# Attention scores of two slots together and probabilities times V in threes, with all tasks placed anew

## The chip, the core and the metric

The kernel runs on one core of a Trainium2 chip. The core has five engines with instruction streams of their own: PE (TensorE: matmuls and transposes, which write to PSUM), DVE (VectorE), ACT (ScalarE), POOL (GpSimd, no access to PSUM) and SP (SyncE, here for DMAs only). They wait for each other on semaphores. PSUM has eight banks of 128 partitions by 512 f32. The metric is device time in microseconds (us); times below are us unless marked ns.

## The reference

8192 tokens (64 rows of 128) go through an embedding and one transformer layer, all f32, width 192:

```python
h = tok(...)                    # x = turns[ids]; einsum of powers 0..4 of x with poly_coeffs, + pos; layernorm
q1, k1, v1 = _qkv(x, W_qkv1)    # x = layernorm(h); 12 heads of 16
q2, k2, _  = _qkv(x, W_qkv2)
attn1 = softmax(q1 @ k1.T * scale); attn2 = softmax(q2 @ k2.T * scale)      # 128 x 128 in each row of tokens
out = (attn1 - lam * attn2) @ v1            # lam per head; then rms norm, W_proj, b_proj
h = h + out
h = h + ffn(layernorm(h))       # 4 experts, hidden 768, gelu; each token goes to the one with the largest gate
```

## The kernel before

**Groups and steps.** Two rows (256 tokens) are a group; 32 groups. The first phase is a software pipeline written out without loops: steps -4 to 36, each of 12 slots. In step s each engine does its tasks of the groups s+4 to s-5: a plan per engine (`PE_PLAN`, `ACT_PLAN`, `DVE_PLAN`, `POOL_PLAN`) gives each task a slot and an offset, so `"F2": (3, 3)` is done in slot 3 of step s for group s+3. Inside a slot the order of the code holds. Each engine is in order, so a task that waits holds all behind it.

**A group's way.** POOL gathers the embedding rows (`gather`) and makes powers (`PW`); PE transposes them (`F1`) and multiplies (`F2`); DVE adds positions and takes statistics (`E1`, `st1`, `ag1`, `E2`); POOL finishes h (`R1`, `H0`); again statistics (`st2`, `ag2`, POOL `R2`); ACT normalises (`xh0`, `xh1`), POOL makes the low f16 part (`XL`); PE transposes (`F3`, copied by ACT as `xT`) and projects Q and K (`F4`, `F5`, `F6`, with ACT `qkh` and DVE `qkl` as high and low part) and V (`Va`, `Vb`, ACT `v`, POOL `VL` = V times lam). SP writes Q and K to DRAM and reads them back stacked by head pair.

**Attention.** Two softmaxes of 12 heads are 24 heads a row, six chunks of 4 heads; the two rows of a group make 12 chunks, one for each slot. In slot k: PE computes the scores of a chunk into `s_bank[k % 2]` (line 779); DVE takes their maxima (line 1165); two transposes (`NM0`, `NM1`), an ACT copy (`nmT`) and a DMA put the negated maxima into a 49th row of Q; 11 slots after the scores PE computes them again transposed, with the maximum subtracted, into `t_bank` (line 785); ACT takes the exponential (line 926) into one of 4 `probs` buffers; 2 slots later PE multiplies with V (line 803) into `o_bank`, three chunks to a bank; ACT copies (`o0` to `o3`), PE transposes back (`KO0` to `KO3`), DVE divides (`c0` to `c3`, `m0`, `m1`) and subtracts (`oo0`, `oo1`). Score and transposed matmuls of one slot use different halves of PE's rows and are issued alternately.

**After it.** ACT sums squares (`sq`) and rounds (`oh`), POOL the low part (`SO`) and `rms`; PE transposes and projects (`KT`, `KPa`, `KPb`); DVE adds (`h1`), norms again (`st3`, `ag3`, POOL `R3`, DVE `xn3`, ACT `x3h`, POOL `X3L`); PE transposes (`KG`) and computes the gate (`GL`); DVE picks the expert (`g1` to `g3`), PE ranks the tokens (`RK`), DVE finds each token's row (`r1`, `r2`), POOL scatters the rows to the experts' lists (`scatter`).

**PSUM.** Two score banks, one `t_bank`, one `o_bank`, four `misc` banks. `BANK_OF` gives each PE task a misc bank; `claim` makes it wait until the last user of that bank was read (`READ_BY`).

**The second phase** loops over 35 tiles of 256 rows of one expert each, with four banks for the hidden layer and two for the output.

**DVE's slot** is: some short tasks, the slot's maxima, the other tasks.

## Time and profile before

| | us |
|---|---|
| median of 3 runs | 1041.79 (1040.57 to 1050.79) |
| the profiled execution | 1046.02, of which 1044.3 is the span from the first to the last instruction |

| engine | busy, share of the span |
|---|---|
| PE matmuls | 890.7 (85%) |
| PE weight loads (overlap the matmuls) | 617.0 (59%) |
| DVE | 743.9 (71%) |
| ACT | 652.1 (62%) |
| POOL | 595.9 (57%) |

A busy time leaves out gaps between instructions that wait for nobody else. Ends of matmuls are modelled. In a row of the timeline or of the waits, what stands in brackets is how long the engine sat idle before the instruction, and what ended that ("issue": nothing that the profile shows). A chain of one engine's starts tells more of its own work than its busy time.

### The profile page before, as it was taken

How to read it: one execution, taken by the hardware profiler on the slowest of the kernel's cores; microseconds unless marked ns; L12 is line 12 of the kernel's file. 1: busy time of each engine (PE TensorE's matmuls, PEld its weight loads, DVE VectorE, ACT ScalarE, POOL GpSimd, SP SyncE). 2: the span in 40 equal slices, each digit the busy share in tenths (PEclk: the TensorE clock that was granted, in tenths of full speed). 3: DMA queues.
4: the chain of work that ended last, by engine and by line, in shares of the span. 5: the costliest groups of instructions: out<-in, count | busy, mean ns of one | idle time of the engine just before them, and what ended most of it. 6: DMA issues, size and time to landing. Idle time of an engine off the chain costs nothing.

```text
span 1044.3 us, 35413 instructions
## 1 busy us (share of the span) xinstructions
PE 890.7 (85%) x11931; PEld 617.0 (59%) x11932; DVE 743.9 (71%) x2085; ACT 652.1 (62%) x1409; POOL 595.9 (57%) x1055
## 2 busy tenths in 40 slices
PE   1669999989899999899899999986519999999995
PEld 0435566555565566556555666554317787887784
DVE  2456888887888788788888888865365666666663
ACT  0316778777787688678777887865535445444441
POOL 5553677787788677687778777532431233223322
PEclk9757999999999899899999999978558999999998
DMA  3373656656575557565667675546332222222220
GB/s 80 60 93 89 121 101 115 136 103 116 107 142 110 103 111 142 103 111 104 139 119 117 119 137 113 121 89 165 97 126 90 77 93 89 77 89 93 86 78 9
DMA packets 157317, 108.85 MB, mean 104 GB/s; under 512 B 17652, under 2 KB 146790, under 8 KB 157174
## 3 DMA queue, kind: packets, MB, share of 16 engines
q1 hardware_dynamic: 141554, 79.94, 40.2%
q0 software_dynamic: 9504, 19.68, 5.7%
q10 hardware_dynamic: 6116, 7.36, 2.5%
q8 instruction: 86, 1.41, 0.7%
q14 instruction: 57, 0.47, 0.2%
HBM read 59.91 MB, written 47.20 MB: 103 GB/s over the span
## 4 chain that ended last, share of the span: by engine, by line
PE 70%; DVE 11%; issue 7%; POOL 3%; DMA 3%; ACT 3%; ACTq 0%; SPq 0%; DVEq 0%; POOLq 0%
PE s_bank L779 10%; PE o_bank L803 9%; PE misc L708 7%; PE s_bank L844 6%; PE misc L672 6%; PE o_bank L856 5%; PE misc L856 5%; PE misc L664 5%; PE misc L724 4%; DVE nm L1165 4%; PE t_bank L844 3%; PE misc L844 3%; PE misc L694 2%; DVE bst L1134 2%; PE t_bank L785 2%
## 5 line engine op out<-in xcount | busy, mean ns | idle before, releaser
L926 ACT ACTIVATE probs<-t_bank 128x512 f32<-128x512 f32 x384 | 228.0, 594 | 129.3 <-PE t_bank L785 122.6
L1165 DVE TENSOR_REDUCE nm<-s_bank 128x4 f16<-128x512 f32 x384 | 260.4, 678 | 66.9 <-PE s_bank L779 62.9
L779 PE MATMUL s_bank<-Ks_all,Qs_all 48*128 48x128 f16 x1536 | 155.6, 224 | 48.0 <-DVE nm L1165 19.2
L626 POOL DMA_INDIRECT out_dram<-xn,tokens x70 | 72.8, 1040 | 188.2 <-DVE xn L1402 177.5
L785 PE MATMUL t_bank<-Qs_all,Ks_all 49*128 49x128 f16 x1536 | 165.6, 226 | 6.5 <-DMA Qs_all<-nmT 5.2
L779 PEld LDWEIGHTS s_bank<-Ks_all,Qs_all 48*128 48x128 f16 x1536 | 93.0, 96 | 116.8 <-issue 66.1
L708 PE MATMUL misc<-xT,wqkv 128*128 128x256 f16 x960 | 148.2, 291 | 8.9 <-DVE qkl L1283 6.3
L708 PEld LDWEIGHTS misc<-xT,wqkv 128*128 128x128 f16 x960 | 83.8, 102 | 54.6 <-issue 28.8
L785 PEld LDWEIGHTS t_bank<-Qs_all,Ks_all 49*128 49x128 f16 x1536 | 92.5, 96 | 9.3 <-DMA Qs_all<-nmT 5.4
L867 ACT ACTIVATE xT<-misc 128x768 f16<-128x768 f16 x50 | 40.6, 811 | 86.6 <-PE misc L664 62.1
L576 POOL DMA_INDIRECT turn<-in_L_tok_turns_dram,idx x64 | 65.1, 1017 | 34.6 <-POOL idx L571 24.9
L803 PE MATMUL o_bank<-probs,Vl 128*17 128x128 f32 x1536 | 82.8, 289 | 0.1
L803 PE MATMUL o_bank<-probs,Vx 128*17 128x128 f32 x1536 | 82.2, 287 | 0.0
L1384 DVE CAST Qs_all<-probs 128x512 f16<-128x512 f32 x105 | 46.6, 443 | 48.7 <-ACT probs L1037 48.6
L867 ACT ACTIVATE qkh<-misc 128x512 f16<-128x512 f32 x96 | 57.2, 595 | 32.5 <-PE misc L708 32.5
L552 POOL DMA_INDIRECT routed<-row,slot_i x64 | 65.8, 1028 | 20.1 <-issue 17.7
L1386 DVE TENSOR_TENSOR Qs_all<-probs,Qs_all 128x512 f16<-128x512 f32 x105 | 73.0, 695 | 3.6
L1283 DVE TENSOR_TENSOR qkl<-misc,qkh 128x512 f16<-128x512 f32 x96 | 65.2, 680 | 14.6 <-ACT qkh L867 14.5
L724 PE MATMUL misc<-ident,ot 128*128 128x128 f32 x384 | 68.9, 290 | 2.4 <-DVE o L1258 1.4
L867 ACT ACTIVATE oT<-misc 128x768 f16<-128x768 f16 x49 | 39.6, 808 | 43.7 <-PE misc L664 43.7
L867 ACT ACTIVATE ot<-o_bank 128x384 f32<-128x384 f32 x128 | 61.6, 481 | 3.0 <-PE o_bank L803 3.0
L856 PE MATMUL o_bank<-Ks_all,Qs_all 128*128 x648 | 57.9, 247 | 0.0
(192 smaller groups left out, 1984.8 us busy)
## 6 DMA issues: line engine op xcount, KB each, us to landing
Qs_all<-qk_dram SPq DMA_DIRECT2D x192, 96.0 KB
Ks_all<-qk_dram SPq DMA_DIRECT2D x192, 96.0 KB
row<-routed SPq DMA_DIRECT2D x35, 400.0 KB, 3.1
qk_dram<-qkh SPq DMA_DIRECT2D x32, 256.0 KB
qk_dram<-qkl SPq DMA_DIRECT2D x32, 256.0 KB
qk_dram<-qkh SPq DMA_DIRECT2D x32, 128.0 KB
qk_dram<-qkl SPq DMA_DIRECT2D x32, 128.0 KB
hb<-in_L_ffn_W_dram ACTq DMA_DIRECT2D x1, 2304.0 KB, 22.0
```

Of the source, the lines that this page charges most:

```text
L626: pool.indirect_dma_start(out=out.rearrange("b s d -> (b s) d"), out_offset=bass.IndirectOffsetOnAxis(ap=tokens[:, c, j:j + 1], axis=0), i ...
L708: mm = pe.matmul(m[:, half * GT:half * GT + GT], wqkv[:, r, part, t * P:t * P + P], xT[:, k, :], start=i == 0, stop=i == len(TERMS) - 1)
L724: mm = pe.transpose(m[:, c * P:c * P + P], ot[w % 2][:, c * P:c * P + P], ident[:, :])
L779: mm = pe.matmul(s_bank[k % 2][:, i * P:i * P + P], Qs[at.par(off)][rows, p, n], Ks[at.par(off)][rows, p, n], start=True, stop=True)
L785: mm = pe.matmul(t_bank[k_t % TBANKS][:, i * P:i * P + P], Ks[at.par(off_t)][rows, p, n], Qs[at.par(off_t)][rows, p, n], start=True, stop= ...
L803: mm = pe.matmul(o_bank[w % OBANKS][32 * j:32 * j + HD + 1, (cc % 3) * P:(cc % 3) * P + P], (Vx if w % 2 == 0 else Vl)[c][:, b, head, :], ...
L844: mm = pe.matmul(bank_[:, (t - 2 * k) * GT:(t - 2 * k + 1) * GT], w1f[:, bass.ds(at_w, P)], xe[at.par(0, 2)][:, ck, :], start=i == 0, stop ...
L856: mm = pe.matmul(y_bank[c][:, j * D:j * D + D], hid[:, c, x, k, j * P:j * P + P], w2f[:, bass.ds(e_down * (2 * HT * D) + (w * HT + k) * D, ...
L867: nc.scalar.activation(dst, src, ACT.Copy).then_inc(done, 1)
L926: nc.scalar.activation(probs[k % 4][:, :], t_bank[k % TBANKS][:, :], ACT.Exp, scale=SCALE)\
L1165: V.tensor_reduce(nm[at.par(off)][:, b, k % 2, 4 * (cc // 2):4 * (cc // 2) + 4], s_bank[k % 2][:, :].rearrange("n (i m) -> n i m", i=4), A ...
L1386: V.tensor_tensor(hid[:, c, 1, 2 * k:2 * k + 2, :], g, hid[:, c, 0, 2 * k:2 * k + 2, :], ALU.subtract).then_inc(S["hl_set"], 1)
```

## The change

- The step of PE goes by pairs of slots. A pair has the scores of two chunks (into both score banks), then the transposed scores of two chunks (into two `t_bank`s), each alternating between the halves of PE's rows, then at most one block of V products, then the pair's tasks (`F2` ahead of the V block).
- The V products of three chunks (a whole `o_bank`) are issued together, in four places of a step (`PV_PLAN`); `probs` has 6 buffers for 4.
- DVE goes by pairs too: first maxima, short tasks of the first slot, second maxima, then the rest of both slots.
- The transposed scores come 12 slots behind the scores (11 before).
- `misc` has three banks for four. NM0, RK, NM1 and GL write to spare columns of a bank that F1, F2, F3 and KP use, and each of the two readers waits for both writers.
- Nearly all tasks have new slots, on all engines. `VL` also waits for V products of two groups earlier.
- PE's wait for DVE's preparation moves from the start of step 1 to the first V block. The banks of the second phase get other names.

```diff
-TBANKS, OBANKS = 1, 1
-LAG_S, LAG_T, LAG_PV = 6, 17, 19
+LAG_S, LAG_T = 6, 18
+PROBS = 6
...
-PE_PLAN = {"F5b": (0, 1), "F1": (0, 3), "NM0": (1, -1), "F6a": (1, 1), "RK": (1, -5), "F6b": (2, 1), "KO1": (2, -2),
-           "KT": (3, -3), "F2": (3, 3), "KO2": (5, -2), "KG": (5, -4), "KPa": (5, -3), "Va": (6, 1),
-           "KPb": (6, -3), "F3": (7, 2), "NM1": (8, -1), "Vb": (8, 1), "KO3": (9, -2), "GL": (9, -4), "F4a": (9, 2),
-           "F4b": (10, 2), "KO0": (10, -1), "F5a": (11, 2)}
-ACT_PLAN = {"xT": (8, 2), "qkh0": (10, 2), "qkh1": (1, 1), "qkh2": (3, 1), "nmT0": (1, -1), "nmT1": (8, -1), "o0": (9, -1),
-            "o1": (0, -2), "o2": (3, -2), "o3": (6, -2), "powersT": (1, 3), "oT": (4, -3), "v": (8, 1),
-            "sq0": (7, -2), "sq1": (0, -3), "oh": (1, -3), "x3h": (2, -4), "gT": (6, -4), "xh0": (2, 2),
...
+PV_PLAN = {0: (10, -1), 1: (0, -2), 2: (4, -2), 3: (6, -2)}
+PE_PLAN = {"F1": (0, 3), "NM0": (1, -1), "KO0": (1, -2), "KO1": (2, -2), "F6a": (2, 1), "F6b": (2, 1), "Va": (3, 1), "Vb": (3, 1),
+           "F2": (4, 3), "RK": (4, -5), "KT": (5, -3), "KO2": (6, -2), "KG": (6, -4), "F3": (7, 2), "NM1": (7, -1),
+           "KO3": (8, -2), "KPa": (8, -3), "KPb": (8, -3), "GL": (9, -4), "F4a": (9, 2), "F4b": (9, 2), "F5a": (10, 2),
+           "F5b": (11, 2)}
+ACT_PLAN = {"xT": (8, 2), "qkh0": (10, 2), "qkh1": (0, 1), "qkh2": (3, 1), "nmT0": (1, -1), "nmT1": (8, -1), "o0": (11, -1),
+            "o1": (1, -2), "o2": (5, -2), "o3": (7, -2), "powersT": (1, 3), "oT": (6, -3), "v": (5, 1),
+            "sq0": (9, -2), "sq1": (11, -2), "oh": (0, -3), "x3h": (3, -4), "gT": (7, -4), "xh0": (2, 2),
-DVE_PLAN = {"m0": (5, -2), "m1": (10, -2), "oo0": (6, -2), "oo1": (11, -2), "st1": (5, 3), "ag1": (6, 3),
-            "ag2": (11, 3), "ag3": (10, -3), "qkl0": (0, 1), "qkl1": (1, 1), "qkl2": (4, 1), "c0": (11, -1),
-            "c1": (3, -2), "c2": (8, -2), "c3": (9, -2), "E1": (4, 3), "E2": (6, 3), "st2": (10, 3), "h1": (7, -3),
-            "st3": (9, -3), "xn3": (1, -4), "g1": (9, -4), "g2": (10, -4), "g3": (11, -4), "r1": (2, -5),
-            "r2": (3, -5)}
-POOL_PLAN = {"SO": (1, -3), "VL": (9, 1), "rms": (1, -3), "scatter": (4, -5), "R2": (11, 3), "XL": (5, 2), "R1": (5, 3),
-             "gather": (7, 4), "R3": (0, -4), "H0": (8, 3), "PW": (9, 4), "X3L": (2, -4)}
+DVE_PLAN = {"m0": (3, -2), "m1": (8, -2), "oo0": (5, -2), "oo1": (10, -2), "st1": (6, 3), "ag1": (7, 3),
+            "ag2": (11, 3), "ag3": (10, -3), "qkl0": (11, 2), "qkl1": (0, 1), "qkl2": (4, 1), "c0": (1, -2),
+            "c1": (3, -2), "c2": (7, -2), "c3": (8, -2), "E1": (5, 3), "E2": (7, 3), "st2": (10, 3), "h1": (9, -3),
+            "st3": (9, -3), "xn3": (2, -4), "g1": (10, -4), "g2": (0, -5), "g3": (1, -5), "r1": (5, -5),
+            "r2": (6, -5)}
+POOL_PLAN = {"SO": (1, -3), "VL": (0, 0), "rms": (1, -3), "scatter": (7, -5), "R2": (11, 3), "XL": (5, 2), "R1": (7, 3),
+             "gather": (2, 4), "R3": (10, -3), "H0": (8, 3), "PW": (10, 4), "X3L": (4, -4)}
-MISC = 4
-BANK_OF = {"F1": 1, "NM0": 3, "NM1": 3, "F6": 0, "RK": 1, "KT": 2, "KO1": 3, "F2": 1, "KO2": 2, "KG": 0, "KP": 3, "V": 1,
-           "F3": 0, "KO3": 2, "GL": 3, "F4": 0, "F5": 2, "KO0": 3}
+MISC = 3
+BANK_OF = {"F1": 2, "NM0": 2, "KO0": 1, "KO1": 2, "F6": 0, "V": 1, "RK": 2, "F2": 2, "KT": 0, "KO2": 1, "KG": 2, "NM1": 0,
+           "F3": 0, "KO3": 1, "KP": 2, "GL": 2, "F4": 1, "F5": 0}
+ASIDE = GB * D
+BESIDE = {"NM0": "F1", "RK": "F2", "NM1": "F3", "GL": "KP"}
...
+        def both_there(eng, at, name, sem_, mul, add):
+
+            off = PE_PLAN[name][1]
+            if at.active(off):
+                ge(eng, sem_, at.val(off, mul, add))
...
+                    ge(pool, S["pv_done"], at.val(off, NCH, -2 * NCH))
...
+            def active(at, base):
+                return at.active(PE_PLAN[base if base in PE_PLAN else base + "a"][1])
             def claim(at, name):
+                base = base_name(name)
+                bank_ = misc[BANK_OF[base]]
+                place = bank_[:, ASIDE:] if base in BESIDE else bank_
+                if name.endswith("b") or (base in BESIDE and active(at, BESIDE[base])):
+                    return place
                 n = PE_TASKS.index(name)
-                if name.endswith("b"):
-                    return misc[BANK_OF[base_name(name)]]
                 order = [(at, t) for t in PE_TASKS[:n]][::-1] + [(at.before(), t) for t in PE_TASKS[::-1]]
                 for at_, t in order:
-                    if BANK_OF[base_name(t)] == BANK_OF[base_name(name)] and at_.active(PE_PLAN[t][1]):
-                        sem_name, per, nth = READ_BY[base_name(t)]
+                    last_ = base_name(t)
+                    if BANK_OF[last_] == BANK_OF[base] and at_.active(PE_PLAN[t][1]):
+                        sem_name, per, nth = READ_BY[last_]
                         ge(pe, S[sem_name], at_.val(PE_PLAN[t][1], per, nth))
-                        break
-                return misc[BANK_OF[base_name(name)]]
+                        if last_ not in BESIDE:
+                            break
+                return place
...
+                for slot in range(0, SLOTS, 2):
...
+                    if at.active(off):
+                        ge(pe, S["s_used"], at.val(off, NCH, k))
+                        for i in range(4):
+                            for a in range(2):
+                                rows, p, n = head_of(k + a, i, HD * 3)
+                                mm = pe.matmul(s_bank[a][:, i * P:i * P + P], Qs[at.par(off)][rows, p, n],
+                                               Ks[at.par(off)][rows, p, n], start=True, stop=True)
+                                if i == 3:
+                                    mm.then_inc(S["s_ready"], 1)
+                    off, k = chunk_of(slot, LAG_T)
...
+                        if k % CH == 0:
+                            ge(pe, nm_in[k // CH][at.par(off)], at.turned(off, 32))
+                        ge(pe, S["p_ready"], at.val(off, NCH, k))
+                        for i in range(4):
+                            for a in range(2):
+                                rows, p, n = head_of(k + a, i, HD * 3 + 1)
+                                mm = pe.matmul(t_bank[a][:, i * P:i * P + P], Ks[at.par(off)][rows, p, n],
+                                               Qs[at.par(off)][rows, p, n], start=True, stop=True)
+                                if i == 3:
+                                    mm.then_inc(S["t_ready"], 1)
+                    if PE_PLAN["F2"][0] == slot:
+                        task(at, "F2")
+                    for w in range(4):
+                        if PV_PLAN[w][0] == slot and at.active(PV_PLAN[w][1]):
+                            weighted(at, w, PV_PLAN[w][1])
...
+                        if slot <= PE_PLAN[name][0] < slot + 2 and name != "F2":
...
+            def weighted(at, w, off):
+                c, b = at.par(off), w // 2
+                if w == 0:
+                    if at.const + off == 0:
+                        pe.wait_ge(S["setup_dve"], 1)
+                    ge(pe, S["v_set"], at.val(off, 1, 1))
+                if w % 2 == 1:
+                    ge(pe, S["vl_set"], at.val(off, GB, b + 1))
+                ge(pe, S["o_set"], at.val(off, 4, w))
+                for k in range(3 * w, 3 * w + 3):
+                    ge(pe, S["p_ready"], at.val(off, NCH, k + 1))
+                    for j in range(4):
+                        head = (4 * (k % CH) + j) % HEADS
+                        mm = pe.matmul(o_bank[32 * j:32 * j + HD + 1, (k % 3) * P:(k % 3) * P + P],
+                                       (Vx if w % 2 == 0 else Vl)[c][:, b, head, :], probs[k % PROBS][:, j * P:j * P + P],
+                                       start=True, stop=True)
+                    mm.then_inc(S["pv_done"], 1)
...
-                        ge(act, S["pv_done"], at.val(off, NCH, k - 3))
-                        nc.scalar.activation(probs[k % 4][:, :], t_bank[k % TBANKS][:, :], ACT.Exp, scale=SCALE)\
+                        ge(act, S["pv_done"], at.val(off, NCH, k + 1 - PROBS))
+                        nc.scalar.activation(probs[k % PROBS][:, :], t_bank[k % 2][:, :], ACT.Exp, scale=SCALE)\
...
-                for slot in range(SLOTS):
-                    slot_step(at, slot)
+                for slot in range(0, SLOTS, 2):
+                    maxima(at, slot)
+                    begin(at, slot)
+                    maxima(at, slot + 1)
+                    finish(at, slot)
+                    begin(at, slot + 1)
+                    finish(at, slot + 1)
```

## Rows read from the trace of the kernel before

**Rows 1.** Busy times by stretch: length, engines (instructions), granted clock, DMA share, GB/s.

```profile
178.69:675.07 496.38, 455.90 (x7063) 295.98 (x7061) 413.67 (x1264) 389.28 (x863) 375.55 (x699) 0.98 0.63 118
304.24:323.96 19.72, 18.72 (x295) 12.17 (x293) 17.09 (x54) 16.09 (x37) 16.04 (x31) 1.00 0.68 124
323.96:348.31 24.35, 21.30 (x296) 13.15 (x295) 17.58 (x55) 16.29 (x37) 16.10 (x31) 0.86 0.49 101
340.00:342.00 2.00, 1.86 (x20) 1.11 (x21) 1.03 (x3) 0.60 (x1) 1.52 (x7) 0.50 1.24 135
```

**Rows 2.** Timeline of DVE: start, duration, operation; first and last of 25.

```profile
178.69 0.15 DVE L1240 TENSOR_REDUCE taken<-taken 128x4 f16<-128x12 f16 x1
...
675.07 0.15 DVE L1240 TENSOR_REDUCE taken<-taken 128x4 f16<-128x12 f16 x1
```

**Rows 3.** Waits of DVE, 178.69 to 675.07: sum, count, longest.

```profile
DVE nm L1165 <- PE s_bank L779: 37.5, 39, 1.4
```

**Rows 4.** Waits of PE, the same stretch.

```profile
PE s_bank L779 <- DVE nm L1165: 14.6, 27, 1.2
PE s_bank L779 <- issue: 11.2, 9, 2.4
```

**Rows 5.** Timeline of POOL, one step from R2 to R2.

```profile
300.32 0.19 POOL L496 TENSOR_SCALAR rs<-mv 128x2 f32<-128x2 f32 x1
...
303.54 0.58 POOL L507 TENSOR_TENSOR os<-oo,os 128x128 f16<-128x128 f32 x1 [0.69 <-ACT os L867]
...
307.00 1.10 POOL L552 DMA_INDIRECT routed<-row,slot_i  x1 [0.17 <-issue]
...
310.67 0.30 POOL L489 TENSOR_SCALAR rs<-mv 128x2 f32<-128x2 f32 x1 [0.21 <-DVE mv L1139]
...
312.75 1.08 POOL L576 DMA_INDIRECT turn<-in_L_tok_turns_dram,idx  x1 [0.83 <-POOL idx L571]
...
318.06 0.98 POOL L532 TENSOR_TENSOR Vl<-Vx,lam 128x192 f32<-128x192 f32 x2
...
320.05 0.19 POOL L496 TENSOR_SCALAR rs<-mv 128x2 f32<-128x2 f32 x1
```

**Rows 6.** Timeline of PE, a slot's work and a late matmul.

```profile
303.45 0.41 PE L803 MATMUL o_bank<-probs,Vx 128*17 128x128 f32 x8
303.79 0.72 PE L708 MATMUL misc<-xT,wqkv 128*128 128x256 f16 x5
304.35 0.49 PE L724 MATMUL misc<-ident,ot 128*128 128x128 f32 x3
304.77 0.23 PE L779 MATMUL s_bank<-Ks_all,Qs_all 48*128 48x128 f16 x1
...
304.95 0.22 PE L779 MATMUL s_bank<-Ks_all,Qs_all 48*128 48x128 f16 x1
...
305.10 0.41 PE L803 MATMUL o_bank<-probs,Vx 128*17 128x128 f32 x8
...
340.13 0.26 PE L779 MATMUL s_bank<-Ks_all,Qs_all 48*128 48x128 f16 x1 [2.27 <-issue]
```

**Rows 7.** Costliest groups: busy time, mean ns, idle before and its cause.

```profile
L1165 DVE TENSOR_REDUCE nm<-s_bank 128x4 f16<-128x512 f32 x384 | 260.4, 678 | 66.9 <-PE s_bank L779 62.9 <-issue 1.1
...
L803 PE MATMUL o_bank<-probs,Vl 128*17 128x128 f32 x1536 | 82.8, 289 | 0.1
...
L1324 DVE SCALAR_TENSOR_TENSOR e<-emb,mv,gamma 128x192 f32<-128x192 f32 x64 | 23.6, 410 | 0.4 <-DVE mv L1139 0.3
```

**Rows 8.** Timeline of POOL, an early step of the fill.

```profile
32.94 0.19 POOL L571 COPY idx<-ids 128x2 int32<-128x2 int32 x1
...
35.77 0.83 POOL L590 TENSOR_TENSOR e<-e,rs 128x384 f32<-128x384 f32 x1
```

**Rows 9.** Durations of one line (least, median, most ns).

```profile
L507 POOL TENSOR_TENSOR os<-oo,os x24: 427/429/580, 199.1 to 673.9; 128x128 f16<-128x128 f32 x24
```

More of the change, by code:

```diff
@@ L234, in build @@
         nmT = sb("nmT", [VH, GT], F16)
-        probs = [sb(f"probs{c}", [P, 512], F32) for c in range(4)]
+        probs = [sb(f"probs{c}", [P, 512], F32) for c in range(PROBS)]
         ot = [sb(f"ot{c}", [P, 3 * P], F32) for c in range(2)]
@@ L294, in build @@
         s_bank = [bank(f"s_bank{c}") for c in range(2)]
-        t_bank = [bank(f"t_bank{c}") for c in range(TBANKS)]
-        o_bank = [bank(f"o_bank{c}") for c in range(OBANKS)]
+        t_bank = [bank(f"t_bank{c}") for c in range(2)]
+        o_bank = bank("o_bank")
         misc = [bank(f"misc{c}") for c in range(MISC)]
-        u_bank, y_bank = s_bank + t_bank + misc[2:3], o_bank + misc[3:4]
+        u_bank, y_bank = s_bank + t_bank, [o_bank, misc[2]]
         qk_dram = nc.dram_tensor("qk_dram", [3, 2, QK, GT], F16, kind="Internal").ap()
@@ L950, in step @@
                         ge(act, S["f3_ready"], at.val(off, 1, 1))
+                        both_there(act, at, "NM1", S["nm_ready"], 2, 2)
                         ge(act, S["v_ready"], at.val(off, 1, 0))
@@ L1148, in step @@
                     prepare(at)
-                for slot in range(SLOTS):
-                    slot_step(at, slot)
-                    if at.it is None and (at.const, slot) == (NG + 2, 5):
+                for slot in range(0, SLOTS, 2):
[5 more added lines that the diff above has]
+                    finish(at, slot + 1)
+                    if (at.const, slot) == (NG + 2, 4):
                         expert_weights(0, 1)
-                    if at.it is None and (at.const, slot) == (NG + 3, 5):
+                    if (at.const, slot) == (NG + 3, 4):
                         expert_weights(2, 3)
@@ L1167, in maxima, with begin @@
                                     AX.X, ALU.max, negate=True).then_inc(S["s_used"], 1)
-            def slot_step(at, slot):
-                E = EXPERTS
+            E = EXPERTS
+            def begin(at, slot):
                 def due(name):
@@ L1246, in slot_step, with finish, due @@
                                   token_no[:, bass.ds(at.val(off, GB, 0), GB)].unsqueeze(2)).then_inc(S["id_set"], 1)
-                maxima(at, slot)
+            def finish(at, slot):
+                def due(name):
+                    return DVE_PLAN[name][0] == slot and at.active(DVE_PLAN[name][1])
                 for w in range(4):
@@ L1259, in slot_step @@
                                 .then_inc(S["o1_set"], 1)
+                for b in range(GB):
+                    if due(f"m{b}"):
+                        off = DVE_PLAN[f"m{b}"][1]
+                        o = misc[BANK_OF[f"KO{2 * b + 1}"]][:, 0:3 * P].rearrange("n (h r) -> n h r", r=32)
+                        ge(dve, S["rc2_set"], at.val(off, GB, b + 1))
+                        ge(dve, S["oo_set"], at.val(off, GB, b))
+                        V.tensor_tensor(o2[:, :, :], o[:, :, 0:HD], last(rc2[:, :], HD), ALU.mult)\
+                            .then_inc(S["o2_set"], 1)
                 if due("g1"):
```

73 lines of the change are left out of this document (16 added, 57 removed).

## The prediction

> **What bounds the kernel now.** I read the busy times by stretch first [rows 1]. Before 178.7 us the pipeline fills; from there to 675.1 us it is full; then it drains, and the rest of the 1044.3 us is the expert phase, which the change touches only in the names of its PSUM banks. The full part is nearly half of the span, so the question is what one step costs there. DVE's sum of the rows taken (once a step) starts 25 times from the first of these rows to the last [rows 2]: 24 steps in 496.38 us, 20.68 us each. An undisturbed step is 19.72 us, and in it PE is busy 18.72, DVE 17.09, ACT 16.09 and POOL 16.04 us [rows 1].
>
> PE looks like the bound, but its busy time is modelled and its waits count too. The waits of DVE and PE on each other come next. DVE idles 37.5 us in the 24 steps for scores, 1.56 us a step [rows 3]; PE idles 14.6 us for maxima, and 11.2 us in nine gaps for nothing that the profile names [rows 4]. So the two bound each other in turn: in some slots PE is late, in others DVE, and 19.7 us is more than either needs. No line of PE's list names a DMA, so the Q and K transfers have room.
>
> Third, POOL. Its 16.04 us leave out gaps that are its own: the 0.83 us between its copy of the indices and the gather, for one, waits for nobody else [rows 5]. From one R2 to the next it takes 19.73 us, and in that it waits for others only twice, 0.69 us for ACT and 0.21 us for DVE [rows 5]. So POOL has 19.73 - 0.90 = 18.8 us of work in a step, whatever PE does. This is the floor the change meets.
>
> The difference between 19.7 and 20.7 us is mostly PE's nameless gaps: one of 2.27 us, behind which a matmul lasts 0.26 in place of 0.22 [rows 6] and the granted clock is 0.50, the 1.2 GHz level [rows 1], makes its step 24.35 us [rows 1], 4.6 more than an undisturbed one.
>
> **The change part by part.**
>
> Scores and transposed scores in pairs. Before, a slot has four score and four transposed matmuls side by side: the first starts at 304.77, the fourth at 304.95, and the next kind at 305.10 [rows 6]: 0.06 us apart, then 0.15 to change over, 0.33 in all. After, two slots have eight and eight in a row: seven times 0.06 and one change-over, 0.57 in place of 0.66. Six times a step that is 0.5 us; the bounds are 0 (each kind still pays its change-over) and 0.5.
>
> Probabilities times V in threes. One slot's eight passes take PE 0.34 us (303.45 to 303.79) [rows 6]; the eight span 0.41 from first start to last end, and one lasts 0.29 [rows 7], so the starts lie within 0.12 and some 0.22 is change-over. Three in a row should cost 0.22 + 3 x 0.13 = 0.61 in place of 1.02; four times a step 1.6 us. Bounds 0 and 1.6. Together PE gets up to 2.1 us of a step, and falls well below POOL's 18.8 us. If the second saving fails, PE still has 18.72 - 0.5 = 18.2, so the time hardly hangs on its size.
>
> Both maxima first on DVE. No instruction is added. But PE may now issue a pair's scores only when both maxima before are done; until now the other buffer let it run one ahead. Queued behind that wait are the transposed scores (and ACT's exponentials on them), the V products and all tasks. DVE must bridge the hand-over, about 0.33 us of scores and 0.1 of signal, with other work. Of its 17.09 us a sixth is 2.85 per pair, two maxima of 0.60 (0.68 each, overlapping [rows 7]) leave 1.65, and at most 0.6 of that lies between the maxima: over 1.0 us covers 0.43. I take 0; without cover it is 6 x 0.43 = 2.6 us a step.
>
> A new loop comes from one bank less: F4 now waits for the product m1 that DVE makes behind both maxima of the same pair. Maxima 1.2, reciprocal and m1 0.5 (another instruction of m1's size takes 0.41 [rows 7]), F4 1.1 (two of the 0.56 from 303.79 to 304.35 [rows 6]), scores 0.33 and two signals of 0.1 make 3.3 us, against a sixth of POOL's step, 3.13. Bounds 0 (the m1 of this pair comes earlier than worked here) and 0.5 (all of the 0.5 late); I take 0.2.
>
> Small outputs in spare columns (NM0, RK, NM1, GL). Each reader in such a bank also waits for its neighbour's writer. The writers are the next tasks on PE, 0.2 to 0.3 us later, and the readers are on ACT and DVE, which idle 3.6 and 2.6 us of an undisturbed step [rows 1]; 0, at most 0.3 a step.
>
> POOL's order. The same twelve tasks, 18.8 us. Scatter moves from slot 4 to 7 and waits for r2 on DVE in slot 6; behind it R1, H0, R3, PW and R2 queue. Ahead of it now stand VL (1.0 at 318.06), SO, rms and X3L (303.54 to 307.00, 3.5 [rows 5]), XL (the like of X3L, 1.1) and the gather (2.8 [rows 8]): 8.4 us of POOL's cycle, an estimate. r2 falls after DVE's first maximum of the fourth pair, about 3.5 pairs of 3.13 or 11 us into PE's step. So POOL's cycle settles 2 to 3 us behind PE's, and as PW is next to last in it, with R2 and some 1.6 us behind it, PW ends about 1 us into PE's next step, just before PE comes to F1 (behind 0.57 of scores and 0.61 of V products). The wait is 0 if this holds, up to 1 us a step if not; I take 0.1, being nearer the first. SP's order is as before, and the DMA waits that PE doesn't have now stay absent as long as a step is over 18 us.
>
> So an undisturbed step goes to 18.8 + 0.2 + 0.1 = 19.1 us. PE's nameless gaps remain, but now PE has 2 us of slack in a step, so I keep a third of their 0.96 us: 19.43. Saved: 24 x (20.68 - 19.43) = 30 us.
>
> The fill. In five early steps the gather stands on POOL between R1 and H0, in the chain that each step waits for: 32.94 to 35.77 us is 2.8 [rows 8]. The gather now comes five slots earlier, where POOL waits for ACT anyway. That would be 14 us for five; but the new order puts V ahead of F2 on PE, at half clock there, so I take 10. Bounds 3 and 15. The drain I leave at 0: there each group waits for its own chain of tasks, not for the slots of others, and no task of that chain is taken away.
>
> The sum goes against the profiled execution, 1046.0 us of which 1044.3 is span: 1046 - 40 = 1006. The runs' median is 4.2 lower, so 1002.
>
> **The rivals.**
> POOL bound, as above: 0.52, time 1002, range 988 to 1016.
> Everything hides, the gaps too: step 18.8, 24 x 1.88 + 15 = 60 us saved, 982. For it speaks POOL's sum; against, that no step so far meets its floor: 0.07.
> The waits only move: PE and DVE stall each other at other places (F4 on m1, scores on both maxima), step 20.2, fill 5: 1042 - 12 - 5 = 1025, between 1015 and 1040. For it speaks that today's 19.7 is such a coupling: 0.23.
> POOL stretched by DVE. POOL's times are not fixed: the first subtraction of SO lasts 427 to 580 ns, median 429 [rows 9], so something holds it up now and then. If DVE's instructions on two SBUF operands did that, E2 twice (0.41 each [rows 7]) and oo twice, taken at the same 0.41, the most is 1.6 us a step: 21.0 in place of 19.43, the full part loses 24 x 0.3 = 8 us, the fill gives 10, and the time is 1040. Against it, a median 2 ns above the least: 0.05. The Trainium skill, SBUF — State Buffer, section Who interferes with whom, says that a DVE instruction with two SBUF inputs and a GpSimd instruction that reads SBUF take the same read interface, and that one blocks the other. By that rule the trace agrees in kind (580 against 429 ns); how often they would meet in the new order no row shows.
> Slower, scatter late: DVE has 17.1 us of work in a step, so r2 may come late and hold POOL, and R1, H0 and R2 behind it. With a wait of w the step is 18.8 + w; with the fill's 10 us it decides at 18.8 + w = 21.1, w = 2.3. At w = 3.5 the time is 1042 + 24 x 1.62 - 10 = 1071. Against it, the 2 to 3 us that POOL can settle behind PE at no cost: 0.07.
> Slower, clock: PE now idles some 3 us a step in short waits. If the clock falls in them to 1.2 GHz as behind the 2.27 us gap, a step pays what that one paid beyond its gap, 4.6 - 2.3 = 2.3 us. With 40 us to lose it decides at 17 of 24 steps; in all, 1002 + 55 = 1057. Against it, PE's present waits for maxima, 0.6 us a step [rows 4], leave the full part's clock at 0.98 [rows 1]: 0.06. The Trainium skill, TensorE: Matmul & The Clock Gate, section A second HAM failure mode: psum-queue depth-cycling, tells of a kernel whose clock went up and down because PE idled briefly and often between groups of matmuls. The rows show a fall only behind one long gap, so by that rule alone this rival would weigh more than I give it.
>
> **How the numbers follow.** A measurement of this kernel tells about 1% from no change, so faster means under 1031. Forecast and full hiding, and 0.13 of the moved waits, lie there: 0.72. The rest of the moved waits and the stretched POOL: 0.15. The two slower ones: 0.13. The range leaves out the slower ones and some of the fast end: 982 to 1038.
>
> **What would show it.** Right: POOL's waits in the full part near nothing, and PE's waits grown to 2 to 3 us a step; three V products in a row starting within 0.5 us; steps of 19.0 to 19.5 us; fill shorter by 10 us. Wrong: scatter waiting over 2 us for r2; granted clock of the full part under 0.95; POOL's instructions longer; steps near 20.5 with DVE and PE both idle.

## The result, and the profile after

The changed kernel takes 967.95 us (median of 4 runs, 964.68 to 969.51) against 1041.18 of the kernel before on the same chip: 0.928 of its time, with a 95% interval of 0.921 to 0.936. The profiled execution took 968.50 us, its span is 966.4. The direction was forecast; 1002 was 34 us too much, and the time lies below the range.

Busy times by stretch, after (columns as in [rows 1]): the full part (24 steps, from one of DVE's sums of the rows taken to another, as in [rows 2]), one step in it, the drain, the expert phase.

```profile
162.53:606.97 444.44, 403.74 (x7048) 313.04 (x7046) 418.92 (x1263) 375.99 (x861) 366.11 (x697) 1.00 0.66 132
310.57:328.98 18.41, 16.89 (x298) 13.12 (x296) 17.46 (x56) 15.75 (x38) 15.68 (x30) 1.00 0.65 133
606.97:706.76 99.79, 51.73 (x800) 37.65 (x798) 57.22 (x185) 52.01 (x100) 37.69 (x52) 0.68 0.44 126
706.76:966.40 259.64, 243.07 (x2520) 201.02 (x2520) 157.89 (x315) 116.35 (x245) 72.79 (x70) 0.97 0.25 78
```

The same stretches before are 178.69 (the fill), 496.38 [rows 1], then 108.85 and 260.36 us. So the 77.9 us of span are won like this:

| stretch | forecast | measured |
|---|---|---|
| full part, 24 steps | 20.68 to 19.43, 30 | 444.44 / 24 = 18.52, so 51.9 |
| fill | 10 | 178.69 - 162.53 = 16.2 |
| drain | 0 | 108.85 - 99.79 = 9.1 |
| expert phase | 0 | 0.7 |

Waits in the full part, after (engine, line, what ended the wait: sum, count, longest): PE, then DVE, then POOL.

```profile
PE misc L707 <- DVE hit L1249: 13.3, 20, 0.8
PE misc L683 <- POOL xs L519: 10.8, 22, 0.5
PE misc L683 <- POOL row L519: 5.9, 20, 0.5
PE t_bank L803 <- DMA Qs_all<-nmT: 1.8, 4, 0.6
...
PE misc L727 <- DVE o L1294: 1.6, 3, 0.6
...
PE s_bank L790 <- DVE nm L1196: 0.5, 1, 0.5
```

```profile
DVE nm L1196 <- PE s_bank L790: 13.5, 50, 0.7
```

```profile
POOL routed L563 <- DVE slot_i L1312: 4.8, 3, 2.0
```

The nine nameless gaps are gone, and of the 14.6 us for maxima [rows 4] 0.5 are left. What PE waits for now are tasks: at F1 (L707) 0.55 us a step, at F3 and KG (L683, for POOL's `XL` and `X3L`) 0.7. For F1 the view names DVE's `hit`. By the code F1 waits only for the first of `hit`'s two updates, which came 2.2 us ahead of it; POOL's powers ended 0.21 us ahead, as they do in e1 below, where the view names them. So F1 waits for the powers. DVE's wait for scores fell from 37.5 [rows 3] to 13.5 us. DVE's busy time did not fall (413.67 before, 418.92 after), so it is now busy for 17.46 of 18.52 us a step.

A pair of slots on PE, after (timeline):

```profile
317.91 0.40 PE L790 MATMUL s_bank<-Ks_all,Qs_all 48*128 48x128 f16 x8
318.15 0.39 PE L803 MATMUL t_bank<-Qs_all,Ks_all 49*128 49x128 f16 x8
318.47 0.85 PE L830 MATMUL o_bank<-probs,Vx 128*17 128x128 f32 x24
319.25 0.50 PE L727 MATMUL misc<-xT,wqkv 128*128 128x256 f16 x3
```

From start to start, the two kinds of scores take 0.56 us (0.57 forecast) and three V products 0.78 (0.61 forecast, 1.02 before).

One step of POOL, after, from R3 to R3 (timeline):

```profile
302.01 0.19 POOL L499 TENSOR_SCALAR rs<-mv 128x2 f32<-128x2 f32 x1
...
303.58 0.22 POOL L621 TENSOR_TENSOR powers<-powers 128x16 f32<-128x16 f32 x1
...
306.24 0.43 POOL L517 TENSOR_TENSOR os<-oo,os 128x128 f16<-128x128 f32 x1
...
309.31 1.09 POOL L587 DMA_INDIRECT turn<-in_L_tok_turns_dram,idx  x1 [0.83 <-POOL idx L582]
...
313.92 1.01 POOL L563 DMA_INDIRECT routed<-row,slot_i  x1 [0.17 <-issue]
...
319.41 1.00 POOL L609 TENSOR_TENSOR hb<-h,bproj 128x384 f32<-128x384 f32 x1
320.50 0.19 POOL L499 TENSOR_SCALAR rs<-mv 128x2 f32<-128x2 f32 x1
```

This step is 18.49 us, and POOL waits for no other engine in it. By that view alone POOL's sum is the bound, 0.3 us below the floor that was forecast. The experiments show that it is only one of three.

### The profile page after: what moved, and what is told of

Its sections match the earlier page's. It is cut to its first block, busy times and chain, and to the rows that moved or that the text cites. A ratio compares the mean times of both kernels' runs of the same rounds, so it can differ in the third digit from the quotient of the medians.

```text
span 966.4 us, 35167 instructions
## 1 busy us (share of the span) xinstructions
PE 813.4 (84%) x11931; PEld 635.9 (66%) x11932; DVE 750.3 (78%) x2085; ACT 635.3 (66%) x1409; POOL 588.2 (61%) x1055
## 4 chain that ended last, share of the span: by engine, by line
PE 36%; POOL 34%; issue 11%; DMA 6%; DVE 5%; ACT 3%; SPq 2%; ACTq 1%; POOLq 1%; DVEq 0%
PE s_bank L868 6%; PE t_bank L868 6%; PE o_bank L880 6%; PE misc L880 5%; POOL routed L563 4%; DMA Qs_all<-nmT 4%; POOL turn L587 4%; POOL rs L501 3%; PE misc L683 2%; POOL h L607 2%; PE misc L727 2%; POOL hb L609 2%; POOL Vl L543 2%; POOL e L601 2%; PE o_bank L830 2%
## 5 line engine op out<-in xcount | busy, mean ns | idle before, releaser
L1196 DVE TENSOR_REDUCE nm<-s_bank 128x4 f16<-128x512 f32 x384 | 254.3, 679 | 31.7 <-PE s_bank L790 28.5
L727 PE MATMUL misc<-xT,wqkv 128*128 128x256 f16 x960 | 128.4, 284 | 11.8 <-DVE o L1294 4.7
L727 PEld LDWEIGHTS misc<-xT,wqkv 128*128 128x128 f16 x960 | 92.0, 101 | 35.0 <-issue 10.5
L803 PE MATMUL t_bank<-Qs_all,Ks_all 49*128 49x128 f16 x1536 | 77.4, 221 | 15.7 <-DMA Qs_all<-nmT 9.8
L790 PE MATMUL s_bank<-Ks_all,Qs_all 48*128 48x128 f16 x1536 | 79.1, 223 | 13.3 <-DVE nm L1196 13.3
L743 PE MATMUL misc<-ident,ot 128*128 128x128 f32 x384 | 72.6, 300 | 2.9 <-ACT nmT L891 1.8
L790 PEld LDWEIGHTS s_bank<-Ks_all,Qs_all 48*128 48x128 f16 x1536 | 44.7, 96 | 44.2 <-DVE nm L1196 20.4
L803 PEld LDWEIGHTS t_bank<-Qs_all,Ks_all 49*128 49x128 f16 x1536 | 52.1, 96 | 19.7 <-DMA Qs_all<-nmT 11.8
L683 PE MATMUL misc<-ident,row 128*128 128x128 f16 x402 | 34.9, 225 | 29.7 <-POOL row L519 14.2
L830 PE MATMUL o_bank<-probs,Vl 128*17 128x128 f32 x1536 | 57.7, 286 | 0.0
```

The source lines that it names most:

```text
L727: mm = pe.matmul(m[:, half * GT:half * GT + GT], wqkv[:, r, part, t * P:t * P + P], xT[:, k, :], start=i == 0, stop=i == len(TERMS) - 1)
L790: mm = pe.matmul(s_bank[a][:, i * P:i * P + P], Qs[at.par(off)][rows, p, n], Ks[at.par(off)][rows, p, n], start=True, stop=True)
L803: mm = pe.matmul(t_bank[a][:, i * P:i * P + P], Ks[at.par(off)][rows, p, n], Qs[at.par(off)][rows, p, n], start=True, stop=True)
L830: mm = pe.matmul(o_bank[32 * j:32 * j + HD + 1, (k % 3) * P:(k % 3) * P + P], (Vx if w % 2 == 0 else Vl)[c][:, b, head, :], probs[k % PROB ...
L1196: V.tensor_reduce(nm[at.par(off)][:, b, k % 2, 4 * (cc // 2):4 * (cc // 2) + 4], s_bank[k % 2][:, :].rearrange("n (i m) -> n i m", i=4), A ...
```

## The experiments

All compute the reference in full. "Step" is the step of the full part; edits are cut to their core, and those without a note stand against the changed kernel. An experiment on the kernel before says so. Ratios are against the kernel before, run beside each experiment; it took 1034 to 1041 us there, so microseconds of two experiments can differ by 0.7% from that alone.

### Which wait were the nameless gaps?

The four long gaps of before (1.9 to 2.4 us) all stand before slot 11's first score matmul [rows 6]. Behind it, in the same slot, come the first transposed scores that need the second row's negated maxima, which a DMA brings. Their wait stands in the code ahead of both kinds. If that DMA is the cause, a larger lag of the transposed scores ends the gaps; if PE stalls by itself, they stay.

**e3: before, one slot more of lag.**

```diff
-LAG_S, LAG_T, LAG_PV = 6, 17, 19
+LAG_S, LAG_T, LAG_PV = 6, 18, 19
```

> The kernel before with one number changed: the transposed scores come 12 slots behind the scores and not 11, the products with V stay where they are, and so come one slot behind the transposed scores and not two. Theory (the gaps of PE of about 2 us that the profile gives no cause for are waits for the second row's negated maxima, one of whose packets stood on its DMA engine behind a fetch of instructions; one slot more covers them): the gaps go, the mean step falls from 20.7 to 19.8 us, 15 to 22 us in all, so 1019 to 1026 us. Rival (the gaps are PE's own, it runs out of instructions whenever it is the engine that sets the pace): the gaps stay, 1036 to 1046 us, or some slower as V products now wait for their exponentials.

1106.47 us, 1.064 of before [1.056, 1.072], most steps 21.88. No wait "issue" is left on PE, but the experiment is flawed: with an even lag both kinds of a slot lie on the same half of PE's rows.

```profile
412.29 0.23 PE L779 MATMUL s_bank<-Ks_all,Qs_all 48*128 48x128 f16 x1
412.36 0.22 PE L785 MATMUL t_bank<-Qs_all,Ks_all 49*128 49x128 f16 x1
412.42 0.22 PE L779 MATMUL s_bank<-Ks_all,Qs_all 48*128 48x128 f16 x1
```

They start 0.06 to 0.07 apart, where before a pair starts within 0.01 (304.77 [rows 6], and 304.78 for the transposed one).

**e7: before, two slots more of lag**, so the halves differ again; the tasks behind the V products come one slot later.

```diff
-LAG_S, LAG_T, LAG_PV = 6, 17, 19
+LAG_S, LAG_T, LAG_PV = 6, 19, 20
+# o0 to o3, KO0 to KO2, c0, c1: one slot later
```

> The kernel before with the transposed scores 13 slots behind the scores (11 before), an odd number, so that the two kinds of a slot keep to different halves of PE's rows; products with V 14 slots behind (13 before), and the copies, transposes and reciprocals that follow one slot later where needed. Theory (PE's gaps without a cause are waits for the negated maxima of the second row): the gaps go, mean step 19.8 to 20.0, so 1018 to 1030 us. Rival (PE's own, whatever it waits for): 1034 to 1046 us.

1049.49 us, 1.010 [1.007, 1.013]. PE's waits in its full part:

```profile
PE s_bank L779 <- ACT probs L926: 12.6, 23, 0.6
PE s_bank L779 <- DVE nm L1165: 10.8, 23, 0.5
...
PE t_bank L785 <- issue: 0.7, 1, 0.7
PE s_bank L779 <- issue: 0.4, 1, 0.4
```

The long gaps are gone, nearly all its steps last 20.75 us, and the clock of the stretch is 1.00. But the lag brought a wait of 0.55 us a step for exponentials, and the time did not fall. So the lag removes the gaps; it doesn't by itself give the time back.

The semaphore that PE waits for settles which wait it was. In all nine gaps of [rows 4], the short ones too, PE's matmul starts 0.09 us after the last update that the maxima's DMA makes to its semaphore (425.02 and 425.11, for one). From the end of ACT's copy to that last update it takes up to 5.0 us before (median 2.7), up to 4.8 in e7 (2.7) and up to 4.8 in the changed kernel (3.0). So the transfer is still late at times; with the larger lag PE comes for it later.

The packets of the trace say what was late. A maxima transfer is 24 packets of 256 B. In each of the four long gaps one or two started 0.6 to 1.3 us after the last of the others (at 423.93, the others by 422.60), and PE went on 1.2 to 2.1 us after the late one (425.11). In each an instruction fetch of 16 KB was under way (422.49 to 423.95), and in three of the four the late packet landed as it ended. Over the full part of before, the 24 packets need 1.07 us at most in the 25 transfers without such a fetch beside them, and 1.45 to 2.28 us in 11 of the 23 with one. That both went through the same DMA engine is argued from these times, not shown. The Trainium skill, DMA: Bandwidth & Descriptors, section Why a DMA increments its semaphore by 16 and not by 1, says that only the full count tells that all data landed; the trace agrees: 22 or 23 landed packets of 24 released nothing.

### What is the placing on PE worth?

**e4: V products singly**, one chunk ahead of the pair's scores, one between the two kinds, one behind. **e12: the pair's tasks between the V products** of pairs 4, 6 and 10.

```diff
+                    for w in block: weighted(at, w, PV_PLAN[w][1], 0)   # ahead of the scores
...
+                    for w in block: weighted(at, w, PV_PLAN[w][1], 1)   # ahead of the transposed scores
```

> The changed kernel with the threes undone: of the three chunks of a V block one is multiplied ahead of the pair's scores, one between the scores and the transposed scores, one behind these, with the same matmuls in the same pair. Each pays its own change-over, 3 x 0.34 in place of 0.78 us, so PE gets about 1.0 us a step more, and one or two change-overs of the scores come on top. Theory (POOL is the step; PE idles some 1.5 us in it): within 6 us of the changed kernel, 966 to 974. Rival (PE and DVE set the step): the full 24 us, 990 to 995.

```diff
+                    for j in range(3):
+                        for w in block: weighted(at, w, PV_PLAN[w][1], j)
+                        if slot > 0 and j < len(names): task(at, names[j])
```

> The changed kernel with the threes undone in three of the four V blocks: in the pairs of slots 4, 6 and 10 the pair's own tasks stand between the chunks, so each chunk pays its change-over again, 0.22 us, 6 times a step, 1.3 us of PE. Only two of the six (slot 4) lie between F1 and the token's row. Theory of the loop: 0.44 us more in the loop less its 0.27 of slack, 4 to 8 us in all, 970 to 977 us. Rival (PE's own time sets the step): 1.3 x 24 = 32 us, 995 to 1003 us. Rival (POOL's sum alone): 966 to 969 us.

e4: 1042.67 us, 1.003 [0.999, 1.007], step 20.87: all the gain gone, though some 1.2 us of each step is a wait that the edit itself makes (the first chunk for the copy of its `o_bank`). e12 has no such wait on PE: 988.76 us, 0.952 [0.948, 0.958], step 19.18, with ACT's copies waiting for the V products (31.0 us in 42). That fits none of the three ranges expected: the leg of the loop below grows by 0.99 us, where 0.44 was expected. The step loses 0.66 us while PE still has waits to spare. What V costs on PE does reach the time, although PE isn't the busiest engine; which way is shown next.

### Which bound does the step meet now?

POOL's sum (18.5 us) was the forecast's floor. The rival is a loop: PE's F1 of a step, PE and DVE up to each token's row (`r2`), POOL's scatter that waits for it, POOL's tasks behind it (R1, H0, R3, PW), and the next F1 on those powers. Medians of its legs over the full part, and the median of each loop's sum (where steps differ among themselves it is not the sum of the medians). The sum is the step by itself, so what tells is where a leg has slack:

| kernel | F1 to row | row to scatter | scatter to powers | powers to F1 | sum |
|---|---|---|---|---|---|
| after | 8.81 | 1.10 | 8.37 | 0.22 | 18.50 |
| e2 | 9.09 | 0.83 | 8.34 | 0.22 | 18.48 |
| e9 | 8.90 | 0.83 | 8.35 | 0.22 | 18.55 |
| e12 | 9.80 | 0.83 | 8.34 | 0.21 | 19.18 |
| e15 | 9.21 | 1.73 | 8.36 | 0.21 | 19.52 |
| e1 | 10.56 | 0.83 | 9.43 | 0.21 | 21.04 |
| e8 | 11.04 | 0.84 | 11.69 | 0.21 | 23.78 |
| e17 | 9.71 | 0.83 | 7.28 | 0.41 | 18.37 |

The scatter starts 0.83 behind the row at the least, F1 0.21 behind the powers; more than that is slack in the loop. After has 0.3 of it at the scatter: POOL's own work comes last there. e2 and e9 have none: there the loop itself is the step.

**e1: h plus the bias added twice, in H0**, inside the loop. **e15: the second time behind R2**, outside it. Both give POOL the same 1.1 us.

```diff
+                    for done in ("more_set", "hb_set"):          # e1, in H0; e15: once in H0, once behind R2
                     pool.tensor_tensor(hb[...], h0[...], mid(bproj[...], GB), ALU.add)
```

> The changed kernel with one POOL operation done twice in each group: the sum of h and the projection's bias, 1.0 us and about 0.1 to the next. Theory (POOL's twelve tasks one after the other are the step, 18.49 us, and all else hides under them): the step goes to 19.6 us; 24 full steps and some of the fill make 26 to 33 us, so 994 to 1001 us. Rival (PE and DVE, waiting for each other at each pair, set 18.49 and POOL only just fits): the new task fits in part too, less than 10 us more, under 978.

> The changed kernel with the addition of the bias done twice in each group, 1.1 us of POOL, the second one behind R2, outside the stretch from the scatter to the powers; inside that stretch it cost 51 us. Theory (two bounds: POOL's sum, and the loop): only POOL's sum grows, the step is 19.6 us, 24 x 1.1 and some 2 us elsewhere, 992 to 1000 us. Rival (POOL's time costs double wherever it stands): 1012 to 1024 us.

e15: 990.75 us, 0.955 [0.949, 0.960], step 19.52, that is 1.0 more. e1: 1019.19 us, 0.979 [0.971, 0.986], steps of 19.2 where the granted clock is 1.00, and of 20.9 to 22.3 where it is 0.92 or 0.85. Busy times of the full parts (columns as above), 20 steps of e15:

```profile
187.34:578.75 391.41, 342.49 (x5884) 263.81 (x5882) 366.26 (x1063) 317.82 (x721) 334.07 (x621) 1.00 0.65 125
```

and 19 of e1, then PE's and POOL's longest waits in it:

```profile
189.10:587.91 398.81, 347.29 (x5588) 267.61 (x5588) 335.53 (x1009) 300.69 (x685) 319.14 (x590) 0.92 0.56 117
```

```profile
PE misc L710 <- POOL powers L624: 32.2, 19, 1.9
```

```profile
POOL routed L563 <- DVE slot_i L1315: 25.7, 16, 2.0
```

The same work costs 23 us outside the loop and 51 inside (27 and 52 by the ratios). Outside, POOL's sum carries it (the loop has 0.9 us of slack there, at row to scatter). Inside, PE waits for the powers up to 1.9 us in one piece, the granted clock falls in the steps after it, F1 to row grows from 8.81 to 10.56, and POOL waits for the row: the loop pays twice.

**e2: the copy of the indices left out** (the gather reads them from `ids`), POOL 1.0 us less. **e5 and e9: also without `VL`**, DVE multiplying the reciprocals with lambda instead; e9 has four V buffers for three.

```diff
-                    pool.tensor_copy(idx[:, c, :], ids[...])               # e2, e5, e9
-                        pool.tensor_tensor(Vl[c]..., Vx[c]..., last(lam)...)  # e5, e9, twice
+                            V.tensor_tensor(rc2, rcl, lam, ALU.mult)
```

> The changed kernel, in which the gather takes its indices straight from the table of all tokens: POOL's copy of two columns and its wait for that copy (308.29 to 309.31 us in a step of the changed kernel, 1.0 us) are gone. Theory (POOL is the step): the step falls to 17.5 us if POOL still sets it, or to about 18.0 if DVE (17.5 us busy and some 0.5 us of waits) takes over; 12 to 24 us in the full part and up to 5 in the fill, so 940 to 956 us. Rival (PE and DVE set the step): 963 to 968 us.

> The changed kernel with two POOL tasks less, both outside the stretch of POOL's order from the scatter to the powers: the copy of indices (1.0 us, as in the run before this one) and V times lambda (1.0 us; lambda is multiplied into the twelve reciprocals on DVE instead, about 0.2 us twice a step). POOL's work falls to 16.5 us a step. Theory of the loop (the transposes F1 of the powers, 8.7 to 9.0 us of PE and DVE to the token's row, 0.9 to the scatter, 8.6 us of POOL from the scatter over R1, H0 and R3 to the powers, which F1 waits for: 18.3 to 18.5 us): nothing gained, 962 to 969 us. Theory of POOL's sum: the step goes to what DVE needs, 17.7 to 18.1 us, so 944 to 957 us.

> As the run with two POOL tasks less, but V has four buffers (the three of V times lambda are free), so that ACT's copy of V waits for no product with V of its own step any more (it waited 1.5 us a step there). POOL has 16.5 us of work, its order is that of the changed kernel. Theory of the loop (F1, token's row, scatter, powers): 18.5 us a step stay, 962 to 970 us. Rival (that loop has slack; in the run without the copy of indices something else of PE and DVE stood at 18.5): DVE's 17.7 us and waits, 944 to 957 us.

e2: 966.73 us, 0.930 [0.923, 0.936]. e5: 985.31 us, 0.947 [0.940, 0.953]; ACT's copy of V waited 1.5 us there for the V products of its own step, with three buffers. e9 mends that: 966.13 us, 0.932 [0.927, 0.938]. POOL has 1.0 and 2 us less to do in e2 and e9, and the mean step stays 18.5. POOL waits instead, in e9's full part:

```profile
POOL routed L559 <- DVE slot_i L1309: 40.2, 23, 2.3
```

POOL's sum as the one bound falls with this: it is what adding meets, not what taking away frees.

**e13 and e14: the add of the bias moved behind R2**, out of the loop, in e2 and in e9. **e17 and e18: the same, and `m1` between the pair's two maxima**, so that F4's bank comes free sooner.

```diff
-"H0": (8, 3), "PW": (10, 4)
+"H0": (8, 3), "HB": (11, 3), "PW": (10, 4)      # HB: the add of the bias, behind R2
```

> The changed kernel without POOL's copy of indices (1.0 us, which alone gained nothing), and POOL adds the projection's bias to h (1.1 us with its wait) behind R2 and no longer between H0 and the powers. The stretch from the scatter to the powers falls from 8.4 to 7.3 us, the loop to 8.9 + 0.8 + 7.3 + 0.2 = 17.2 us, POOL's sum to 17.5. Theory of the loop: the step falls to the next bound, POOL's 17.5 or DVE's 17.5 and its waits, 17.6 to 18.1 us, so 947 to 960 us. Rival (a second loop of PE and DVE alone, maxima, product with 1/sum and F4, stands at 18.3 to 18.5 too): 961 to 968 us.

> As the run with four buffers of V (POOL 16.5 us a step), with the bias moved behind R2 in the same way. Theory of the loop: 17.2 us of loop, so DVE's 17.7 with its waits sets the step, 17.8 to 18.2, so 949 to 962 us. Rival (PE and DVE alone stand at 18.3 to 18.5): 962 to 970 us.

> As the run with four buffers of V and the bias behind R2 (POOL 16.5 us, loop 17.2 us, steps of 18.22 us where nothing comes late), and DVE does m1 between the two maxima of its pair in place of behind both, so that F4, which waited 0.85 us a step for it, can start 0.6 us sooner; the second maximum comes 0.5 us later, while PE works on F4 (1.2 us). Theory (the third bound near 18.3 is the loop maxima, m1, F4, scores): the step falls by 0.3 to 0.6 us, 17.6 to 17.9, so 950 to 961 us. Rival (DVE's own sum of work and hand-overs is that bound): 963 to 970 us.

e13: 971.17 us, 0.935 [0.929, 0.941]; e14: 968.56, 0.934 [0.929, 0.940]; e17: 968.08, 0.933 [0.928, 0.938]; e18: 971.02, 0.934 [0.928, 0.940]. In e14 the loop has room and POOL has less work, and undisturbed steps last 18.22. In e17 F4's wait falls from 0.82 to 0.35 us a step and the step stays. DVE's wait for scores in e17's full part (22 steps), and the busy times:

```profile
DVE nm L1191 <- PE s_bank L786: 2.9, 5, 1.3
```

```profile
168.26:574.97 406.71, 374.45 (x6467) 289.63 (x6467) 395.64 (x1212) 341.89 (x793) 322.07 (x594) 1.00 0.62 133
```

DVE is busy for 395.64 of 406.71 us and hardly waits. So in e17 its own work, 18.2 us with the gaps between its instructions, is the bound. But the move itself made part of that work: DVE's subtraction `oo` (both operands in SBUF) lasts twice as long there as in the changed kernel. In e17 each falls beside a long sum of POOL's; in the changed kernel 23 don't, and these last 327 to 356 ns. The lines are the full parts of after and e17 (least, median, most ns), then one such pair in e17:

```profile
L1237 DVE TENSOR_TENSOR oo<-o x49: 327/349/692, 162.2 to 606.6; 128x192 f32<-128x192 f32 x49
L1242 DVE TENSOR_TENSOR oo<-o x45: 347/734/1832, 167.6 to 574.6; 128x192 f32<-128x192 f32 x45
```

```profile
361.14 1.00 POOL L601 TENSOR_TENSOR h<-e,beta 128x384 f32<-128x384 f32 x1
```

```profile
361.62 0.73 DVE L1242 TENSOR_TENSOR oo<-o 128x192 f32<-128x192 f32 x1
```

That is 0.6 us of DVE a step more than after. In e18, where DVE has two products less, `oo` has a median of 592 ns, and undisturbed steps last 18.42. In the changed kernel DVE waits for 0.6 us of a step, so its own work there is 17.9 us. So three bounds lie close together: POOL's sum 18.5, the loop 18.2 to 18.5, DVE 17.9, and 18.2 or more where its instructions stretch. No kernel that took work from one of them beat the changed one; how far DVE's stretch alone held e13 to e18 back is open.

**e6, e10, e11: PW four slots earlier** (in e5; in e9 and e1 with the gather at slot 0 as well), to open the loop.

```diff
-"PW": (10, 4)
+"PW": (6, 4)
```

> As the run with four buffers of V, and the loop is opened: the powers in slot 6, ahead of the scatter, and the gather in slot 0 in place of 2, so that its rows have landed by then. Theory of the loop: the step falls to DVE's 17.7 us and 0.2 to 0.5 of waits, 944 to 958 us. Rival: no gain over the run with four buffers.

e6: 987.96 us, 0.950 [0.943, 0.957], level with e5 and under the same wait of ACT. e10: 983.70 us, 0.949 [0.944, 0.955], step 19.01, with a new PE wait at F2 for DVE of 0.85 a step. e11: 1001.77 us, 0.965 [0.959, 0.970], 17 us better than e1, but now SO is late and PE and DVE wait for it. An opened loop put another task late each time; these three tell little of the bound.

### Where did the fill's gain come from?

**e8: the gather back between R1 and H0. e16: the kernel before with the gather at slot 2.**

```diff
-"gather": (2, 4)
+"gather": (7, 4)      # e8; e16 the other way round, in the kernel before
```

> The changed kernel with one number changed: the gather stands in slot 7 again, on POOL between R1 and H0, as in the kernel before, and so inside the stretch from the scatter to the powers. Theory of the loop: 2.8 us more in the loop, a step of about 21.2 us, so 24 x 2.7 = 65 us, and 10 to 15 us of the fill: 1035 to 1055 us. Theory of POOL's sum (the same twelve tasks): the step stays at 18.5, and only the fill's 10 to 16 us are lost: 977 to 985 us.

> The kernel before with one number changed: the gather in slot 2 in place of 7, as the changed kernel has it. Theory (in the first steps the gather stood in the chain of each step, 2.8 us five times; in the full part PE and DVE set the step there and nothing is gained): the fill is 12 to 16 us shorter, 1022 to 1030 us. Rival (the fill's gain came from elsewhere in the new order): 1034 to 1044 us.

From the first PW to the fifth it is 62.55 us before, 48.05 after, 63.8 in e8 and 45.3 in e16: the place of the gather gives these 14.5 of the fill's 16.2 us. From the fifth PW on the same move does something else, so the first sum of the full part comes only 2.5 us sooner in e16 than before. e16 is slower than before, 1060.40 us, 1.022 [1.016, 1.027], since POOL now waits for DVE and ACT (32.9 and 31.6 us in 20 steps). e8 takes 1106.37 us, 1.065 [1.057, 1.072]: the gather's 2.8 us lie inside the loop, F1 waits for the powers, and the clock of the full part falls. PE's wait, then the busy times, in 20 steps:

```profile
PE misc L707 <- POOL powers L621: 78.0, 20, 5.0
```

```profile
211.84:689.48 477.64, 382.77 (x5884) 289.30 (x5882) 338.90 (x1063) 316.38 (x722) 321.68 (x601) 0.86 0.50 103
```

## Why the prediction was wrong on the size

The forecast of 1006 for the profiled execution missed 968.5 by 37.5 us: 24 x 0.91 = 21.8 in the full part, 6.2 in the fill, 9.1 in the drain, 0.7 behind it, less 0.3 by rounding and outside the span. What came is nearest to the rival "Everything hides, the gaps too".

**Gaps, 0.32 us a step: failed.** "No line of PE's list names a DMA, so the Q and K transfers have room" was wrong, and with it "I keep a third". The gaps were waits for a late DMA, not PE's own, in all nine, and the change's own line "12 slots behind the scores (11 before)", which was copied and not priced, covers it: the worst wait for that DMA is now 0.6 us, 1.8 us in four. e7 shows the lag's effect in the kernel before. Of the 0.91 us a step this is 0.32.

**Couplings, 0.3: failed.** F4 on m1 (0.2 taken) waits 1.6 us in 24 steps. PE's wait at F1 (0.1 taken, for PW) is 0.55 a step, but it lies beside POOL's chain, which waits for nobody: no term to add to the floor.

**Floor, 18.8: 0.31 too high, and with the wrong meaning.** The step read for it had slow rows: SO's first subtraction lasted 0.58 there [rows 5] and 0.43 after, R1's first row 0.30 and 0.19. Bounds of 17.9 to 18.5 stand side by side, and the sentence that POOL's cycle "settles 2 to 3 us behind PE's" priced the way from `r2` to the scatter as an offset where it is a leg of a loop.

**Scores in pairs: right** (0.56, forecast 0.57). **V in threes: the size was off.** Eight V products need 0.22 us and the change-over 0.12, where the split was read the other way round, so 4 x 0.24 = 1.0 us a step is saved and not 1.6. "The time hardly hangs on its size" was wrong: e12 gives some of it back and loses 0.66 us a step, since V lies in the leg from F1 to the row (8.81 to 9.80).

**Both maxima first: right.** PE waits 0.5 us for maxima in the whole full part.

**Fill: the mechanism was right.** The working gave 14, 10 was taken, 16.2 came; e8 and e16 put 14.5 of it on the gather. That V ahead of F2 took nothing is read from this number; no run took it apart.

**Drain, 0 forecast: failed.** "No task of that chain is taken away" overlooked that the chain of the last group goes through one `t_bank`. ACT's exponentials of that group, before (start, duration, operation, wait):

```profile
735.32 0.60 ACT L926 ACTIVATE probs<-t_bank 128x512 f32<-128x512 f32 x1 [0.70 <-PE t_bank L785]
...
741.70 0.60 ACT L926 ACTIVATE probs<-t_bank 128x512 f32<-128x512 f32 x1 [0.76 <-PE t_bank L785]
```

and after, with two `t_bank`s, in twos back to back:

```profile
661.59 1.09 ACT L950 ACTIVATE probs<-t_bank 128x512 f32<-128x512 f32 x2 [0.85 <-PE t_bank L803]
...
663.37 1.09 ACT L950 ACTIVATE probs<-t_bank 128x512 f32<-128x512 f32 x2 [0.28 <-PE t_bank L803]
```

The last six exponentials start within 7.7 us before (734.03 to 741.70) and within some 5.1 after (658.81 to about 663.9), 2.6 us less in one half of one step. That the drain's 9.1 us are such pieces is argued from the trace; no run took it apart.

**The slower rivals.** "Scatter late" is the right place with the wrong size: e8 shows what it costs once the loop is 2.8 us longer. "Slower, clock" didn't come: PE idles 1.7 us a step, in pieces of 0.8 at most, at a clock of 1.00. One wait of up to 1.9 us a step (e1) brings 0.92, one of up to 5.0 (e8) 0.86. The Trainium skill, TensorE: Matmul & The Clock Gate, section A second HAM failure mode: psum-queue depth-cycling, has the clock go up and down through brief idling between groups of matmuls. The changed kernel's rows don't show that; e1's and e8's, with longer waits, do. "POOL stretched by DVE" didn't come either: its first subtraction of SO has the median of before, 429 ns. The 580 ns of [rows 9] were no case of two operands: beside that subtraction, at 303.54, DVE ran `xn`, which has one besides its scalars.

```profile
303.47 0.77 DVE L1143 TENSOR_SCALAR xn<-row,mv,rs 128x192 f32<-128x192 f32 x2
```

What came is the reverse, DVE stretched beside POOL (e17, and the last section).

## What to carry to other kernels

A gap that no releaser explains may be a wait that stands in the code ahead of the instruction that the view names: look for what else is waited for there, a DMA above all, before calling it the engine's own, and price every lag that the change alters. On engines that work in order, write out the loops (a task, the other engines, back to the task in the next step) and sum their legs beside each engine's work; work inside a loop can cost twice what the same work costs outside it. Where several bounds lie within some 3%, as here, taking work from one gained nothing.
